# A two-layer graph kernel: part of the second aggregation's row gathers done as one-hot matrix products

## The chip, the cores and the metric

One Trainium2 chip, one of its NeuronCores. The metric is the device time of one execution of the whole kernel, in microseconds (us). Engines are named as in the profile: PE is TensorE, DVE is VectorE, ACT is ScalarE, POOL is GpSimd, SP is SyncE.

## The reference, cut to what matters

6,250 nodes with 256 features in float32 and 200,000 edges, sorted by destination. Two layers, each with a residual. The second layer is the one that the change touches.

```python
h = relu(layernorm(x))
x = x + segment_max(relu((h[dst] - h[src]) @ theta.T + theta_b + h[src] @ phi.T + phi_b), dst)

h = relu(layernorm(x))
# here row and column change places: the sum runs over src, the rows read are those of dst
msg  = edge_weight[:, None] * h[dst]
aggr = segment_sum(msg, src) + (1 + eps) * h
y = relu(relu(aggr @ W1 + b1) @ W2 + b2)
out = x + (y - mean(y)) * scale * rsqrt(var(y) + 1e-10) + offset
```

## The kernel before, in words

**Data.** The 6,250 nodes are 49 blocks of 128 (`NB`), held in SBUF as `x_sb` and `a_sb` (128 partitions x 49 x 256). The 200,000 edges lie as 128 partitions of 1,563 columns (`CP`): partition p holds edges 1563p to 1563p+1562, and one column is 128 edges, one in each partition.

**First stage.** A table of transformed rows is built in HBM (`table_b`), then POOL gathers the source rows of one column after another by indirect DMA (line 464) and DVE folds them by a running maximum (line 1141). Beside it a sorting network reorders the edges by source (lines 1020 to 1106).

**Between the stages.** The result of layer one gets its layer norm; `a_sb` receives `h @ W1` for all nodes (line 662), so that layer two can sum rows that are already multiplied by W1, and SP stores it to HBM as `table_hw` (line 356). The sorted list comes back as `idx1` (node number of the row to read, an integer in each of 1,563 columns) and `weight`.

**Second stage.** This is the part that the change touches. The columns go in `NBATCH` = 392 batches: 390 of 4 columns, then one of 2 and one of 1. Every engine has its own loop over the batches:

- POOL (loop at line 501): for batch n it waits until ACT has weighted batch n-4, then issues one indirect DMA for each column, which reads 128 rows of 1 KB from `table_hw` into a ring of 16 column slots, `gring`.
- ACT (loop at line 667): waits for the DMAs of batch n and for DVE's fold of batch n-2, multiplies each of the four columns by its edge weight (line 672) from `gring` into PSUM, and signals `weighted`. Then, in 196 of the batches, it counts one piece of the list (`count_piece`).
- DVE (loop at line 1225): waits for `weighted`, folds the four columns into a running segmented sum (line 1232) in `sring`, signals `folded`. Small jobs stand behind the folds: making the matrices for the search (lines 971, 977), `own_made` at line 1245, which turns `a_sb` into `(1 + eps) * a_sb + b1`, and `offset_added` at line 1248.
- SP (`store_states`, line 380) stores the folded columns of each batch to HBM.
- PE has one other duty here: `find_piece` (line 755), 196 float32 products of a 128x128 matrix with 512 columns of the list (28 in every fourth). They pick the list rows in which each node's last edge is to be found. They write by turns to two PSUM banks, `found0` and `found1`; ACT counts each piece. `t, part = divmod(n, 6)` spreads the 49 x 4 pieces over the first 294 batches.

The order of work on each engine is that of the program text; there is no planner. All waits are on semaphores. After the stage, `mend` and `nodes` (one gather for each of the 49 blocks) and the final products follow.

**A float32 product in the trace.** One `pe.matmul` or one `find_piece` in float32 leaves two MATMUL records and two LDWEIGHTS records; a transpose leaves one of each. So `product_pair` (line 722: two blocks, two products each) shows as x8, `turn_pair` (line 717: four transposes) as x4.

Of the kernel before, what the change touches and what calls it, by code (L numbers as in the profile page):

```python
# [5 lines left out]
F32 = mybir.dt.float32  # L6
# [12 lines left out]
RECORDS_AT = 8  # L19
LIST_AT = 8  # L20
# [59 lines left out]
def two_gnn_layers(nc, x, src, dst, edge_weight, theta_w, theta_b, phi_w, phi_b,  # L80
# [24 lines left out]
    assert 3 * NB + 8 <= len(UNITS) and 6 * NB + 8 <= NBATCH  # L105
# [24 lines left out]
    with ctx:  # L130
# [77 lines left out]

        rows_in = gring[:, 0:2 * RING, :]
# [13 lines left out]
        mm = [partner[:, 0:512], partner[:, 512:1024]]  # L223

# [45 lines left out]
        b2_loaded, b2_split = sem("b2_loaded"), sem("b2_split")  # L270
        weighted, own_made, offset_added = sem("weighted"), sem("own_made"), sem("offset_added")
# [51 lines left out]
        def landed_upto(n):  # L323

            return 16 * sum(len(BATCHES[i]) for i in range(n % SLOTS, n + 1, SLOTS))
# [84 lines left out]
        def _(pool):  # L410
# [90 lines left out]
            for n in range(NBATCH):  # L501
                if n >= SLOTS:
                    pool.wait_ge(weighted, n - SLOTS + 1)
                pool.sem_inc(waited, 1)
                for k in BATCHES[n]:
                    pool.indirect_dma_start(  # L506
                        gring[:, k % SPAN, :], None, table_hw,
                        bass.IndirectOffsetOnAxis(ap=idx1[:, k:k + 1], axis=0)).then_inc(gathered[1][n % SLOTS], 16)
# [5 lines left out]
        def _(act):  # L514
# [29 lines left out]
            def count_piece(l, t, m):  # L544

                q = 4 * t + m
                act.wait_ge(row_found[l], q + 1)
                w = PIECE if m < 3 else LAST_PIECE
                piece = found[q % 2][:, 0:w]
                last = act.activation(piece, piece, ACT.Sign, bias=node_half[:, t:t + 1], scale=-1.0,  # L550
                                      accum_out=signs[:, t, m:m + 1])
                if m == 3:
                    last = act.activation(after_row[:, t:t + 1], found[q % 2][:, w:w + 1], ACT.Copy)
                last.then_inc(counted[l], 1)
# [112 lines left out]
            for n in range(NBATCH):  # L667
                act.wait_ge(gathered[1][n % SLOTS], landed_upto(n))
                if n >= 2:
                    act.wait_ge(folded[1], BATCHES[n - 2][-1] + 1)  # L670
                for s, k in enumerate(BATCHES[n]):
                    last = act.activation(weighted_row(n, s), gring[:, k % SPAN, :], ACT.Copy,  # L672
                                          scale=weight[:, k:k + 1])
                last.then_inc(weighted, 1)
                t, part = divmod(n, 6)
                if t < NB and 2 <= part < 6:
                    count_piece(1, t, part - 2)
# [26 lines left out]
        def _(pe):  # L704
# [51 lines left out]
            def find_piece(l, t, m):  # L756
# [3 lines left out]
                if q >= 2:  # L760
                    pe.wait_ge(counted[l], q - 1)
                lo = 1 + m * PIECE
                w = PIECE if m < 3 else LAST_PIECE + 1
                pe.matmul(found[q % 2][:, 0:w], pick[:, t % 2, :], listf[:, lo:lo + w], start=True, stop=True)\  # L764
# [87 lines left out]
            for t in range(NB):  # L852
                for m in range(4):
                    find_piece(1, t, m)
            shift_counts(1)
# [23 lines left out]
        def _(dve):  # L879
# [345 lines left out]
            for n in range(NBATCH):  # L1225
# [17 lines left out]
                if t < NB and part == 3:  # L1243
# [3 lines left out]
                if t < NB and part == 5:  # L1247
                    dve.tensor_tensor(x_sb[:, t, :], x_sb[:, t, :], off_rows[:, :], ALU.add).then_inc(offset_added, 1)
                if n == 6 * NB + 2:
                    count_up(1)  # L1250
                if n == 6 * NB + 5:
                    last_edges(1, P * CP)
                if n == 6 * NB + 7:
                    split_b2()
# [64 lines left out]
```

## Time and profile before

| | |
|---|---|
| median of 3 runs | 4173.49 us (4171.22 to 4173.75) |
| profiled execution, its own time | 4168.23 us |
| its span | 4166.4 us |
| PE busy / DVE busy / ACT busy / POOL busy | 1122.4 / 2628.4 / 1667.4 / 3105.8 us |
| mean granted clock of PE | 0.587 |
| DMA | 869.27 MB, mean 209 GB/s |

The page has each engine's busy time, the same in 40 slices of 104 us, and the chain of work that ended last. A digit of a slice is a tenth of it. The second stage fills the slices from the 21st on:

```profile
PE   5334444444444430000332121212121111000006
PEld 4122222222222220000220000000000000000004
DVE  6998888888888887777754444444444444433337
ACT  4344444444444442222344444444444444333335
POOL 6777777777777777777667777777777777777775
PEclk8556666665665665555665555555555555555558
```

PEclk is the granted clock in tenths of 2.4 GHz. Between DMA issues POOL shows a short idle time of 0.30 us, booked as "issue": it waits for nothing there that the profile shows.

### The profile page before, as it was taken

The page shows a single profiled execution, that of the slowest core. Times are in us where ns is not written, and L with a number is a line of the kernel's source. Part 1 is how long each engine was busy: PE and PEld are TensorE (multiplying, and loading weights), DVE is VectorE, ACT ScalarE, POOL GpSimd, SP SyncE. Part 2 cuts the span into 40 slices and gives each one's busy share as a digit, 9 for nine tenths or more (in the row PEclk, how much of TensorE's full clock was granted, in tenths as well). Part 3 has the DMA queues.
Part 4 walks back from the last instruction along what each step waited for, and adds up shares of the span by engine and source line. Part 5 has one row for each costly group of instructions (what it writes and reads, how often), then busy time and mean ns, then how long its engine had stood idle before and what let it go on. Part 6 is the DMA issues. An engine that isn't in the chain of part 4 may idle for free.

```text
span 4166.4 us, 23711 instructions
## 1 busy us (share of the span) xinstructions
PE 1122.4 (27%) x3099; PEld 637.5 (15%) x3099; DVE 2628.4 (63%) x5192; ACT 1667.4 (40%) x3657; POOL 3105.8 (75%) x3252
## 2 busy tenths in 40 slices
PE   5334444444444430000332121212121111000006
PEld 4122222222222220000220000000000000000004
DVE  6998888888888887777754444444444444433337
ACT  4344444444444442222344444444444444333335
POOL 6777777777777777777667777777777777777775
PEclk8556666665665665555665555555555555555558
DMA  8666666666666666666656666666666666666664
GB/s 253 203 214 208 214 209 209 210 213 211 210 213 210 213 214 205 210 204 204 208 181 210 210 208 210 211 211 210 209 209 210 211 211 210 209 209 210 211 210 148
DMA packets 305245, 869.27 MB, mean 209 GB/s; under 512 B 66199, under 2 KB 101182, under 8 KB 305086
## 3 DMA queue, kind: packets, MB, share of 16 engines
q0 software_dynamic: 155328, 424.91, 34.8%
q1 hardware_dynamic: 145981, 439.54, 29.1%
q10 hardware_dynamic: 3776, 3.31, 0.2%
q14 instruction: 134, 1.09, 0.1%
q8 instruction: 26, 0.43, 0.0%
HBM read 436.55 MB, written 430.94 MB: 208 GB/s over the span
## 4 chain that ended last, share of the span: by engine, by line
POOL 50%; issue 27%; DVE 12%; DMA 8%; PE 1%; ACT 1%; SPq 0%; DVEq 0%; POOLq 0%; ACTq 0%
POOL gring L506 33%; POOL gring L464 16%; DMA gring<-table_b,src_i 6%; DVE sring L1141 5%; DVE valbuf L1102 2%; DVE valbuf L1106 1%; DVE swap L1087 1%; PE partner L722 1%; DVE bn L908 1%; DMA table_b<-rows_n 0%; DMA gring<-table_hw,keybuf 0%; POOL gring L489 0%; DMA gring<-states,last_i 0%; DVE sring L1189 0%; SPq L348 0%
## 5 line engine op out<-in xcount | busy, mean ns | idle before, releaser
L506 POOL DMA_INDIRECT gring<-table_hw,keybuf x1563 | 1477.9, 946 | 495.9 <-issue 473.1
L464 POOL DMA_INDIRECT gring<-table_b,src_i x1514 | 1468.4, 970 | 466.0 <-issue 424.7
L1141 DVE SCALAR_TENSOR_TENSOR sring<-sring,keep,gring 128x256 f32<-128x256 f32 x1514 | 724.3, 478 | 298.8 <-DMA gring<-table_b,src_i 274.4
L764 PE MATMUL found<-listf,pick 128*128 128x512 f32 (+1 forms) x784 | 471.8, 742 | 1189.8 <-DVE pick L977 1027.7
L1232 DVE SCALAR_TENSOR_TENSOR sring<-sring,valbuf,swap 128x256 f32<-128x256 f32 x781 | 375.3, 481 | 596.1 <-ACT swap L672 573.1
L672 ACT ACTIVATE swap<-gring,valbuf 128x256 f32<-128x256 f32 x781 | 325.7, 462 | 587.6 <-DMA gring<-table_hw,keybuf 587.5
L1232 DVE SCALAR_TENSOR_TENSOR sring<-sring,valbuf,partner 128x256 f32<-128x256 f32 x392 | 188.3, 480 | 530.9 <-ACT side_mm L672 523.7
L764 PEld LDWEIGHTS found<-listf,pick 128*128 128x128 f32 x784 | 189.8, 274 | 1476.3 <-DVE pick L977 1033.9
L672 ACT ACTIVATE partner<-gring,valbuf 128x256 f32<-128x256 f32 x392 | 171.0, 468 | 599.2 <-DMA gring<-table_hw,keybuf 599.2
L572 ACT ACTIVATE valbuf<-valbuf 128x1664 f32<-128x1664 f32 x171 | 271.7, 1589 | 314.8 <-DVE valbuf L1106 314.6
L568 ACT ACTIVATE partner<-keybuf 128x832 f32<-128x832 f32 (+3 forms) x173 | 148.6, 860 | 504.0 <-DVE keybuf L1096 422.1
L550 ACT ACTIVATE found<-found,node_half 128x512 f32<-128x512 f32 (+1 forms) x392 | 213.4, 544 | 196.2 <-PE found L764 192.6
L1102 DVE COPY_PREDICATED valbuf<-swap,valbuf 128x832 f32<-128x832 int32 (+3 forms) x173 | 226.2, 1309 | 0.0
L1106 DVE COPY_PREDICATED valbuf<-swap,valbuf 128x832 f32<-128x832 int32 (+3 forms) x173 | 225.5, 1305 | 0.0
L717 PE MATMUL found<-ident,sring 128*128 128x128 f32 x298 | 51.6, 298 | 607.6 <-DVE sring L1232 464.9
L1232 DVE SCALAR_TENSOR_TENSOR sring<-sring,valbuf,side_mm 128x256 f32<-128x256 f32 x390 | 187.6, 481 | 13.9
L722 PE MATMUL side_mm<-wb_t,hst 128*128 128x256 f32 x196 | 95.1, 636 | 337.3 <-ACT hst L587 337.3
L1087 DVE TENSOR_TENSOR swap<-keybuf,partner 128x832 f32<-128x832 f32 (+3 forms) x173 | 170.4, 986 | 9.9 <-ACT partner L568 9.7
L1092 DVE TENSOR_TENSOR keybuf<-keybuf,partner 128x832 f32<-128x832 f32 (+3 forms) x173 | 168.8, 977 | 0.0
L1096 DVE TENSOR_TENSOR keybuf<-keybuf,partner 128x832 f32<-128x832 f32 (+3 forms) x173 | 168.8, 976 | 0.0
L672 ACT ACTIVATE side_mm<-gring,valbuf 128x256 f32<-128x256 f32 x390 | 166.8, 457 | 0.0
L807 PE MATMUL partner<-ident,keybuf 128*128 128x128 f32 x286 | 66.2, 407 | 363.7 <-DVE keybuf L1096 362.2
(174 smaller groups left out, 2032.8 us busy)
## 6 DMA issues: line engine op xcount, KB each, us to landing
states<-sring SPq DMA_DIRECT2D x780, 512.0 KB, 3.0
gring<-table_hw,keybuf POOLq DMA_INDIRECT x1563, 3.1
gring<-table_b,src_i POOLq DMA_INDIRECT x1514, 2.9
table_b<-rows_n SPq DMA_DIRECT2D x24, 256.0 KB, 5.6
table_hw<-a_sb SPq DMA_DIRECT2D x24, 256.0 KB, 2.5
out_x<-sring SPq DMA_DIRECT2D x24, 256.0 KB, 2.1
x_sb<-in_x SPq DMA_DIRECT2D x6, 896.0 KB, 14.0
gring<-states,last_i POOLq DMA_INDIRECT x98, 3.2
```

The source lines that it names most:

```text
L464: pool.indirect_dma_start(gring[:, SLOT_OF[k], :], None, table_b, bass.IndirectOffsetOnAxis(ap=src_i[:, k:k + 1], axis=0)).then_inc(gather ...
L506: pool.indirect_dma_start(gring[:, k % SPAN, :], None, table_hw, bass.IndirectOffsetOnAxis(ap=idx1[:, k:k + 1], axis=0)).then_inc(gathered ...
L550: last = act.activation(piece, piece, ACT.Sign, bias=node_half[:, t:t + 1], scale=-1.0, accum_out=signs[:, t, m:m + 1])
L572: act.activation(moved[:, :], vals[:, :], ACT.Copy).then_inc(vals_copied, 1)
L672: last = act.activation(weighted_row(n, s), gring[:, k % SPAN, :], ACT.Copy, scale=weight[:, k:k + 1])
L764: pe.matmul(found[q % 2][:, 0:w], pick[:, t % 2, :], listf[:, lo:lo + w], start=True, stop=True)\
L1087: last = dve.tensor_tensor(scratch(swap, at, width, length), lo, scratch(partner, at, width, length), ALU.is_gt)
L1092: last = dve.tensor_tensor(hi, lo, scratch(partner, at, width, length), ALU.max)
L1102: last = dve.copy_predicated(m_hi, scratch(swap_i, at, width, length), v_lo)
L1106: last = dve.copy_predicated(m_lo, scratch(swap_i, at, width, length), v_hi)
L1141: dve.scalar_tensor_tensor(sring[:, k % SPAN, :], sring[:, (k - 1) % SPAN, :], keep0[:, k:k + 1], row, ALU.add, ALU.max).then_inc(folded[0 ...
L1232: dve.scalar_tensor_tensor(sring[:, k % SPAN, :], sring[:, (k - 1) % SPAN, :], keep1[:, k:k + 1], weighted_row(n, s), ALU.mult, ALU.add)\
```

## The change

Two constants are new, `ROUND = 20` and `ROUNDS = 16`. Of every 20 batches the last one (batches 20, 40, ..., 320) is no longer gathered by DMA. There are 16 such batches of 4 columns, 64 columns of 1,563. Their rows are picked out of `a_sb` by PE: for each of the 49 node blocks a 128x512 matrix holds a 1 where the node number of edge e (one of 4 x 128) equals the node of that partition, and four float32 products of 128x128 with 128x256 add the block's rows into PSUM (`picked_row`, two banks). Over 49 blocks that gives 196 products for a round and 3,136 in all.

How the parts of a round r lie in the loops:

- Batch 20r+1: behind its folds DVE writes `edge_node` (node numbers plus 0.5) and `diag`, four 128x128 diagonal matrices of them. PE multiplies them by ones into `spread_ps` (PSUM): every partition now has all 512 node numbers of the picked batch.
- Batch 20r+2: ACT copies `spread_ps` into SBUF (`spread`), behind its weighting.
- Batches 20r+2 to 20r+18 (17 batches): behind the folds DVE makes 2 or 3 one-hot matrices in each, comparing `spread` with `node_half`, into a ring of three (`onehot`, in the SBUF of `src_i`). It waits until PE has used the one made three before. PE does four products for each, waiting for `onehot_made`.
- Batch 20r+20: ACT waits for all 49 blocks (`onehot_used`) and weights straight out of PSUM. PE begins the next round's first product only when this batch is weighted.

POOL skips the picked batches. `find_piece` and `count_piece` of this layer now use one PSUM bank, `found1`, because `found0` holds `spread_ps`; each find waits for the count before it, and the finds are spread over the batches in PE's new loop. `own_made` moves behind the last round (batches 330 to 378), since `a_sb` must stay as it is until then, and three small jobs move from batches 296 to 301 to batches 325 to 329.

```diff
@@ -17,6 +17,8 @@
...
 RECORDS_AT = 8
+ROUND = 20
+ROUNDS = 16
 LIST_AT = 8
...
@@ -102,7 +104,19 @@
...
     assert ENDS[0] % BATCH == 0 and CP <= SC and PFULL == P - 1 and 0 < PREST and TAIL + 2 * BATCH <= CP
-    assert 3 * NB + 8 <= len(UNITS) and 6 * NB + 8 <= NBATCH
+    assert 3 * NB + 8 <= len(UNITS)
+    PICKED = {ROUND * (r + 1): r for r in range(ROUNDS)}
+    ROUNDS_END = ROUND * ROUNDS + 4
+    assert 6 * NB <= ROUNDS_END and ROUNDS_END + NB + 8 <= NBATCH and ROUND * ROUNDS < ENDS[0] // BATCH
+    def picked_blocks(n):
+        r, i = divmod(n - 2, ROUND)
+        if not (0 <= r < ROUNDS and i < ROUND - 3):
+            return 0, range(0)
+        return r, range(NB * i // (ROUND - 3), NB * (i + 1) // (ROUND - 3))
 
...
@@ -206,6 +220,10 @@
...
 
+        onehot = [src_i[:, 512 * n:512 * (n + 1)].bitcast(F32) for n in range(3)]
+        diag, edge_node = keep0[:, 0:512], keep0[:, 512:512 + BATCH]
         rows_in = gring[:, 0:2 * RING, :]
...
@@ -221,6 +239,12 @@
...
         mm = [partner[:, 0:512], partner[:, 512:1024]]
+        spread_ps, spread = found0, keep0[:, 516:516 + 512]
+        picked_ps = [side_tp[:, 0:512], partner[:, 0:512]]
+        def picked_row(s):
+            return picked_ps[s // 2][:, s % 2 * D:(s % 2 + 1) * D]
 
...
@@ -268,6 +292,8 @@
...
         b2_loaded, b2_split = sem("b2_loaded"), sem("b2_split")
+        diag_made, node_spread, onehot_made, onehot_used = (sem(n) for n in ("diag_made", "node_spread", "onehot_made", "onehot_used"))
+        spread_copied = sem("spread_copied")
         weighted, own_made, offset_added = sem("weighted"), sem("own_made"), sem("offset_added")
...
@@ -322,7 +348,7 @@
...
 
-            return 16 * sum(len(BATCHES[i]) for i in range(n % SLOTS, n + 1, SLOTS))
+            return 16 * sum(len(BATCHES[i]) for i in range(n % SLOTS, n + 1, SLOTS) if i not in PICKED)
 
...
@@ -499,6 +525,8 @@
...
             for n in range(NBATCH):
+                if n in PICKED:
+                    continue
                 if n >= SLOTS:
...
@@ -546,11 +574,12 @@
...
                 w = PIECE if m < 3 else LAST_PIECE
-                piece = found[q % 2][:, 0:w]
+                bank = found1 if l else found[q % 2]
+                piece = bank[:, 0:w]
                 last = act.activation(piece, piece, ACT.Sign, bias=node_half[:, t:t + 1], scale=-1.0,
...
                 if m == 3:
-                    last = act.activation(after_row[:, t:t + 1], found[q % 2][:, w:w + 1], ACT.Copy)
+                    last = act.activation(after_row[:, t:t + 1], bank[:, w:w + 1], ACT.Copy)
                 last.then_inc(counted[l], 1)
...
@@ -665,13 +694,22 @@
...
             for n in range(NBATCH):
-                act.wait_ge(gathered[1][n % SLOTS], landed_upto(n))
+                if n in PICKED:
+                    act.wait_ge(onehot_used, NB * (PICKED[n] + 1))
+                else:
+                    act.wait_ge(gathered[1][n % SLOTS], landed_upto(n))
                 if n >= 2:
...
                 for s, k in enumerate(BATCHES[n]):
-                    last = act.activation(weighted_row(n, s), gring[:, k % SPAN, :], ACT.Copy,
-                                          scale=weight[:, k:k + 1])
+                    row = picked_row(s) if n in PICKED else gring[:, k % SPAN, :]
+                    last = act.activation(weighted_row(n, s), row, ACT.Copy, scale=weight[:, k:k + 1])
                 last.then_inc(weighted, 1)
+                r, i = divmod(n - 2, ROUND)
+                if i == 0 and r < ROUNDS:
+                    act.wait_ge(node_spread, r + 1)
+                    if r:
+                        act.wait_ge(onehot_made, NB * r)
+                    act.activation(spread, spread_ps[:, 0:512], ACT.Copy).then_inc(spread_copied, 1)
                 t, part = divmod(n, 6)
...
@@ -757,11 +795,14 @@
...
                     pe.wait_ge(picked[l], t + 1)
-                if q >= 2:
+                if l and q:
+                    pe.wait_ge(counted[l], q)
+                elif q >= 2:
                     pe.wait_ge(counted[l], q - 1)
...
                 w = PIECE if m < 3 else LAST_PIECE + 1
-                pe.matmul(found[q % 2][:, 0:w], pick[:, t % 2, :], listf[:, lo:lo + w], start=True, stop=True)\
+                bank = found1 if l else found[q % 2]
+                pe.matmul(bank[:, 0:w], pick[:, t % 2, :], listf[:, lo:lo + w], start=True, stop=True)\
                     .then_inc(row_found[l], 1)
...
@@ -849,9 +890,28 @@
...
             pe.matmul(side_tp[:, 0:P], ones[:, :], gate_rows[:, :], start=True, stop=True).then_inc(gate_spread[1], 1)
-            for t in range(NB):
-                for m in range(4):
+            for n in range(NBATCH):
+                t, m = divmod(n - 1, 6)
+                if 0 <= t < NB and m < 4:
                     find_piece(1, t, m)
+                r, i = divmod(n - 1, ROUND)
+                if i == 0 and r < ROUNDS:
+                    pe.wait_ge(diag_made, r + 1)
+                    if r:
+                        pe.wait_ge(spread_copied, r)
+                    pe.matmul(spread_ps[:, 0:512], ones[:, :], diag, start=True, stop=True).then_inc(node_spread, 1)
+                r, some = picked_blocks(n)
+                for t in some:
+                    pe.wait_ge(onehot_made, NB * r + t + 1)
+                    if t == 0 and r == 0:
+                        pe.wait_ge(gate_made[1], 1)
+                    elif t == 0:
+                        pe.wait_ge(weighted, ROUND * r + 1)
+                    for s in range(BATCH):
+                        last = pe.matmul(picked_row(s), onehot[(NB * r + t) % 3][:, s * P:(s + 1) * P], a_sb[:, t, :],
+                                         start=(t == 0 and s % 2 == 0), stop=(t == NB - 1 and s % 2 == 1))
+                    last.then_inc(onehot_used, 1)
             shift_counts(1)
...
@@ -1240,17 +1300,38 @@
...
                     pick_of(1, t)
-                if t < NB and part == 3:
+                if t < NB and part == 5:
+                    dve.tensor_tensor(x_sb[:, t, :], x_sb[:, t, :], off_rows[:, :], ALU.add).then_inc(offset_added, 1)
+                r, i = divmod(n - 1, ROUND)
+                if i == 0 and r < ROUNDS:
+                    columns = BATCHES[ROUND * (r + 1)]
+                    chain(dve.tensor_scalar(edge_node, idx1[:, columns[0]:columns[-1] + 1], 0.5, None, ALU.add))
+                    if r:
+                        dve.wait_ge(node_spread, r)
+                    for s in range(BATCH):
+                        last = dve.tensor_scalar(diag[:, s * P:(s + 1) * P], ident[:, :], edge_node[:, s:s + 1], None, ALU.mult)
+                    last.then_inc(diag_made, 1)
+                r, some = picked_blocks(n)
+                for t in some:
+                    q = NB * r + t
+                    if t == 0:
+                        dve.wait_ge(spread_copied, r + 1)
+                    if q >= 3:
+                        dve.wait_ge(onehot_used, q - 2)
+                    dve.tensor_scalar(onehot[q % 3], spread, node_half[:, t:t + 1], None, ALU.is_equal)\
+                        .then_inc(onehot_made, 1)
+                t = n - ROUNDS_END - 6
+                if 0 <= t < NB:
+                    if t == 0:
+                        dve.wait_ge(onehot_used, NB * ROUNDS)
                     dve.wait_ge(rows_stored[t // 2 % RING], stored_upto(1, t // 2))
...
                         .then_inc(own_made, 1)
-                if t < NB and part == 5:
-                    dve.tensor_tensor(x_sb[:, t, :], x_sb[:, t, :], off_rows[:, :], ALU.add).then_inc(offset_added, 1)
-                if n == 6 * NB + 2:
+                if n == ROUNDS_END + 1:
                     count_up(1)
-                if n == 6 * NB + 5:
+                if n == ROUNDS_END + 3:
                     last_edges(1, P * CP)
-                if n == 6 * NB + 7:
+                if n == ROUNDS_END + 5:
                     split_b2()
```

## Rows read from the trace of the kernel before

**Rows 1.** The page: the chain that ended last, by line, then costliest groups.

```profile
POOL 50%; issue 27%; DVE 12%; DMA 8%; PE 1%; ACT 1%; SPq 0%; DVEq 0%; POOLq 0%; ACTq 0%
L506 POOL DMA_INDIRECT gring<-table_hw,keybuf x1563 | 1477.9, 946 | 495.9 <-issue 473.1
```

**Rows 2.** One line's instructions, L506: duration ns min/median/max, first and last start.

```profile
L506 POOL DMA_INDIRECT gring<-table_hw,keybuf x1563: 942/946/1086, 2113.5 to 4066.2; - x196
DMA to landing us min/median/max: 2.6/3.1/4.1
```

**Rows 3.** Stretches of 100 us: busy time by engine, granted clock, DMA share, GB/s.

```profile
core 0: us, PE busy (x) PEld busy (x) DVE busy (x) ACT busy (x) POOL busy (x), PEclk, DMA share, GB/s
2300.00:2400.00 100.00, 18.59 (x25) 6.98 (x26) 42.48 (x94) 40.79 (x108) 75.63 (x81) 0.55 0.65 212
3700.00:3800.00 100.00, 0.00 (x0) 0.00 (x0) 38.45 (x80) 33.36 (x80) 75.63 (x81) 0.50 0.65 210
```

**Rows 4.** The timeline around batch weighting: start, us, what; in brackets the idle before.

```profile
2300.95 0.95 POOL L506 DMA_INDIRECT gring<-table_hw,keybuf  x1 [0.30 <-issue]
2302.20 0.95 POOL L506 DMA_INDIRECT gring<-table_hw,keybuf  x1 [0.30 <-ACT side_mm L672]
2303.89 0.28 DVE L971 TENSOR_SCALAR pick_low<-iota_f,low 128x128 f32<-128x128 f32 x1
2305.00 1.67 ACT L672 ACTIVATE swap<-gring,valbuf 128x256 f32<-128x256 f32 x4 [3.14 <-DMA gring<-table_hw,keybuf]
2306.76 2.03 DVE L1232 SCALAR_TENSOR_TENSOR sring<-sring,valbuf,swap 128x256 f32<-128x256 f32 x4 [2.58 <-ACT swap L672]
2309.10 5.19 PE L764 MATMUL found<-listf,pick 128*128 128x512 f32 x6 [21.01 <-DVE pick L977]
2312.14 0.19 ACT L550 ACTIVATION_READ_ACCUMULATOR found<-found,node_half 128x1 f32 x1
2316.58 0.63 ACT L550 ACTIVATE found<-found,node_half 128x512 f32<-128x512 f32 x1
```

**Rows 5.** The timeline of PE in the first preparation: two pairs of blocks.

```profile
40.13 1.89 PE L722 MATMUL partner<-wb_t,gring 128*128 128x256 f32 x8
41.86 0.60 PE L717 MATMUL found<-ident,sring 128*128 128x128 f32 x4
42.30 1.89 PE L722 MATMUL partner<-wb_t,gring 128*128 128x256 f32 x8
44.03 0.60 PE L717 MATMUL found<-ident,sring 128*128 128x128 f32 x4
```

**Rows 6.** Short stretches, columns as in rows 3: the granted clock.

```profile
34.00:36.00 2.00, 2.00 (x8) 1.73 (x7) 1.73 (x8) 1.23 (x4) 1.58 (x2) 0.50 0.78 256
40.00:42.00 2.00, 2.00 (x13) 1.74 (x12) 1.47 (x8) 1.66 (x4) 1.70 (x2) 1.00 0.82 235
2309.00:2312.00 3.00, 2.90 (x4) 1.17 (x4) 0.33 (x2) 2.04 (x5) 2.29 (x3) 0.50 0.79 265
2312.00:2314.00 2.00, 2.00 (x4) 0.62 (x2) 1.64 (x4) 0.33 (x2) 1.49 (x2) 0.53 0.45 131
```

**Rows 7.** DVE's comparisons with a column: duration ns min/median/max.

```profile
L958 DVE TENSOR_SCALAR keybuf<-listf x2: 1033/1072/1111, 100.2 to 2110.3; 128x1563 f32<-128x1563 f32 x2
L971 DVE TENSOR_SCALAR pick_low<-iota_f,low x98: 273/281/437, 118.4 to 3563.7; 128x128 f32<-128x128 f32 x98
```

**Rows 8.** The timeline of the first stage: L1062 and L1071 beside POOL, first and last.

```profile
117.41 0.98 POOL L464 DMA_INDIRECT gring<-table_b,src_i  x1 [0.30 <-issue]
117.47 0.59 DVE L1062 TENSOR_SCALAR keybuf<-keybuf 128x832 f32<-128x832 f32 x1
1813.83 0.68 DVE L1071 TENSOR_SCALAR keybuf<-keybuf 128x1024 f32<-128x1024 f32 x1
1813.93 1.41 POOL L464 DMA_INDIRECT gring<-table_b,src_i  x1 [0.30 <-issue]
```

**Rows 9.** The timeline of PE in the last stage, two kinds of product by turns.

```profile
4104.82 1.13 PE L722 MATMUL partner<-wa_t,gring 128*128 128x256 f32 x4
4105.79 0.27 PE L875 MATMUL partner<-b_parts,b_pick 128*128 128x256 bf16 x1
4105.90 1.03 PE L722 MATMUL partner<-wa_t,gring 128*128 128x256 f32 x4
```

## The prediction, made before the changed kernel ran

> **What bounds the kernel now.** I read the chain of waits first. POOL's indirect DMAs hold half of the chain and "issue" another 27%, and the second stage's DMAs at L506 are the largest group, 1563 of them [rows 1]. Then the line itself: each lasts 946 ns, the shortest 942, and from the first start to the last it is 1952.7 us over 1562 steps, **1.250 us each** [rows 2]. POOL issues at an even pace and waits for nobody. The stretches say the same: in 100 us POOL issues 81 times whether PE works (2300 to 2400) or not (3700 to 3800), and DVE and ACT are about 40% busy [rows 3]. The timeline shows the order in a batch: four issues take 5.00 us, the rows land 3.1 us after issue [rows 2], ACT weights in 1.67 us, DVE folds in 2.03 us [rows 4]. So a batch costs 5.00 us and 20 batches 100.0 us, set by POOL. POOL may run four batches ahead. The batch whose first DMA goes out at 2302.20 is weighted from about 2310; four batches before it was done at about 2291.7 (2305.00 + 1.67, less three batches). POOL thus has 10.5 us in hand.
>
> **What the change takes away.** 64 of the 1563 issues: 64 x 1.250 = 80.0 us, if POOL stays the bound. A round of 20 batches then costs POOL 19 x 5.00 = 95.0 us.
>
> **What it adds on PE.** 16 rounds of 196 float32 products, 128x128 by 128x256. Exactly this shape is in the trace: eight records start at 40.13 and the next kind at 41.86 [rows 5], so a record costs 0.216 us and a product, two records, 0.433 us. That is at a granted clock of 1.00 (2.4 GHz) [rows 6], and the eight weight loads are hidden. One node block is four products, 1.73 us; a round is 49 x 1.73 = **84.8 us**. At a clock of 0.50 (1.2 GHz) it is twice that: the six 512-wide find records in 5.19 us [rows 4] are 0.865 us each, against 0.433 us at full clock by the width.
>
> A round's products may start behind the folds of batch 20r+2 and must end before batch 20r+20 is weighted. In this window lie also 16 batches of finds, two thirds of a piece in each: 8 wide ones of 0.86 us and 2.7 narrow ones of about 0.2 us, 7.4 us (the last round has none). And the clock: after idling PE is granted 0.50, as from 2309 to 2312, and 0.53 over the next 2 us [rows 6], so some 4 us pass at half speed before it rises, which costs 2 us at most. PE has done the spread product shortly before, so I take 1 us. The window is then 84.8 + 7.4 + 1.0 = 93.2 us, in which PE never idles: when DVE goes back to its folds two blocks are still to be done, 3.46 us, longer than four folds and one comparison (2.03 + 0.48 us).
>
> **What it adds between rounds.** Nothing of the next round can start until the picked batch is weighted, and the steps stand in a row. From PE's last product: to ACT 0.3; weighting of batch 20r+20, 1.7; a count in two of three batches (0.63 + 0.19 us [rows 4]), 0.5; weighting of the next, 1.7; its folds, 2.1; on DVE the node numbers (a tiny operation, about 0.15) and four 128x128 diagonals of 0.28 us as L971 [rows 7], 1.3; the spread product, 512 wide at the low clock, and its way to ACT, 2.0; ACT's copy of 512 columns, about as long as the 0.63 us of its 512-wide count, 0.7; the first one-hot matrix, 0.5. The sum is **10.8 us** in which PE only does the spread and a find or two.
>
> So PE needs 93.2 + 10.8 = 104 us for 20 batches, POOL 95.0, and before it was 100.0. PE becomes the bound, and the chain through DVE, ACT and PE is late next.
>
> **The other edits.** The one-hot comparison is 128x512 float32 in SBUF with a column as the scalar. L971 (128 wide) takes 0.281 us and L958 (1563 wide) 1.033 us without disturbance [rows 7]; the slope is 0.524 ns a column, so 512 columns cost 0.48 us (bounds 0.28 and 1.03). 784 of them are 380 us on DVE: per batch 2.9 x 0.48 = 1.4 us beside 2.03 us of folds and below 0.5 us of the rest, 3.9 of 5 us. DVE holds it, and while PE is the bound DVE only waits longer. What stands behind its waits for `onehot_used` are the next folds; their lateness is PE's lateness, already in the sum. The single find bank makes PE wait for the count before; ACT is at that count while PE is still busy with blocks, so nothing (bounds 0 and 0.82 us for each of 196 counts, 161 us if every one were bare). `own_made` and the three small jobs move under batches in which DVE is 38% busy [rows 3]: nothing; bare they would be 49 x 0.48 = 24 us. Fewer DMAs: they only make room, nothing.
>
> POOL beside DVE's two-port work: in the first stage 18 wide tensor-scalar operations on float32 in SBUF ran beside POOL's issues. The first left POOL's 0.98 us, the last came with 1.41 us, 0.46 above the median [rows 8]; the 0.28 us ones of L971 left POOL at 0.95 [rows 4]. I take 0.13 us for each one-hot matrix, nearer to the undisturbed end, bounds 0 and 0.46. That is 49 x 0.13 = 6.4 us a round, POOL at 101.4 us, still below 104: hidden. At 0.46 us POOL needs 117.5 us and is the bound.
>
> The Trainium skill ("SBUF — State Buffer", section "Who interferes with whom") has a harder rule: a DVE operation in a two-port mode takes the port pair that GpSimd needs, and the other one blocks for the whole instruction. By it every one-hot matrix would stop POOL for its 0.48 us. Rows 4 and 8 agree only in part. By the rows the sum stays with PE; by the rule it is the fourth rival below.
>
> **The sum**, from the end of weighting batch 2 to the end of weighting batch 320. Before: 318 x 5.00 = 1590. After: folds and first one-hot 2.6; products 16 x 84.8 = 1357; finds 15 x 7.4 = 111, less 2 since they end at batch 294; clock 16; 15 turns between rounds x 10.8 = 162; from the last product to the end of weighting 2.0. Together 1649, **59 us more**. Then POOL's head start comes back: it had been held at batch 324 and issues it at once when batch 320 is weighted, where before it did so 10.5 us after that. Net **+49 us** (59 - 10.5). The profiled execution took 4168.2 us (span 4166.4), 5.3 us below the median of the runs; 4168.2 + 49 = 4217, on the median 4173.5 + 49 = 4222.
>
> **The rivals.**
>
> 1. *PE isn't the bound* (faster). It decides below 95 us a round: the blocks would have to fit into 95.0 - 10.8 - 8.4 = 75.8 us, 1.55 us each or 0.193 us a record, or the turn be half hidden. For it: POOL has 10.5 us in hand, about one turn. Against: the hand is used up in the first rounds and doesn't grow while PE needs more than 95. Price: -80 us, 4093; with 0.13 us on POOL for each one-hot matrix (784 x 0.13 = 102) up to +22, so 4093 to 4195. Chance 0.14 (0.11 clearly faster).
> 2. *PE loses a little at each block* (slower still). Each block waits for a semaphore, and its first weight load stands bare. In the last stage the four records from 4104.82 and one bf16 product reach 4105.90, 1.08 us for 0.87 + 0.11 [rows 9]: 0.1 us lost where the kind changes. At 0.1 to 0.15 us a block: 784 x 0.1 to 0.15 = 78 to 118 us more, 4300 to 4340. Against: rows 5 show no loss between groups that also wait. Chance 0.11.
> 3. *The clock falls inside the windows.* Fully at 1.2 GHz the blocks cost another 1357 us, 5580. Against: PE is never idle there, and under such work the rows show 1.00. Chance 0.02.
> 4. *POOL is stopped by each comparison*, by the whole 0.48 us: -80 + 784 x 0.48 = 376, so +296, 4470. Against: the L971 rows. Chance 0.03.
>
> The forecast, PE as the bound with a full clock, has 0.70; its own range is 4180 to 4283, from a turn of 9 to 13 us (15 x -1.8 to +2.2, so -27 to +33) and from 0.214 to 0.221 us a record (6272 records: -13 to +31).
>
> **How the numbers follow.** The predicted time is 4222. The range 4168 to 4320 leaves out rival 1's clearly faster part and the far ends of rivals 2 to 4. What a measurement can tell from no change is about 0.2%, 8 us. Faster 0.12 (rival 1, and a little of the forecast's low end); the same 0.06 (rival 1 with POOL's lengthening, and the forecast's low end); slower 0.82.
>
> **What would show it.** In the profile after: MATMUL records of `a_sb` with `onehot`, 6272 of them, starting 0.216 us apart, PEclk near 1.0 from 2110 to about 3760; POOL's idle time before L506 booked to ACT's weighting instead of "issue"; about 104 us from one picked batch to the next in rounds 1 to 14 and a gap of about 11 us in PE's blocks at each turn; comparisons of 0.48 us; 1.250 us a column, as before, behind batch 324. It is wrong if the rounds take 95 to 100 us, if the PE records are further apart than 0.22 us, or if the issues at L506 are longer than 1.1 us in the mean.

## The result, and the profile after

The changed kernel takes **4244.0 us** (median of 4 runs, 4240.05 to 4246.94) against 4173.2 us before: ratio 1.017, 95% interval 1.0152 to 1.0188. That is 70.8 us more; 49 us more were predicted. The profiled execution took 4240.05 us with a span of 4238.2 us, 71.8 us above that of before in both.

First the page: the chain that ended last, by engine and by line, and the costliest groups that are new or changed.

```profile
PE 39%; POOL 22%; issue 16%; DVE 13%; DMA 7%; ACT 2%; SPq 0%; DVEq 0%; ACTq 0%; POOLq 0%
L534 POOL DMA_INDIRECT gring<-table_hw,keybuf x1499 | 1456.4, 972 | 587.9 <-issue 434.7
L912 PE MATMUL side_tp<-a_sb,src_i 128*128 128x256 f32 x3136 | 829.1, 388 | 7.2 <-DVE src_i L1321 7.2
L912 PE MATMUL partner<-a_sb,src_i 128*128 128x256 f32 x3136 | 815.1, 383 | 0.0
L1321 DVE TENSOR_SCALAR src_i<-keep,node_half 128x512 f32<-128x512 f32 x784 | 398.3, 511 | 509.9 <-PE partner L912 492.7
```

In [rows 1] POOL held half of the chain and PE 1%. Now PE holds 39% and POOL 22%, and 33 of PE's 39% are the picked products at L912. DVE waits 492.7 us for a buffer that PE has to free. Next, who made POOL wait inside the rounds (engine, line, what it waited for: us in total, times, longest):

```profile
POOL gring L534 <- issue: 342.7, 1118, 2.0
POOL gring L534 <- ACT side_mm L705: 85.3, 34, 6.2
POOL gring L534 <- ACT swap L705: 47.6, 41, 3.6
```

Before, POOL waited for nobody; now 75 issues stood 133 us behind ACT's weighting, up to 6.2 us at a time (some 22 us of it are the usual 0.30 us between two issues). The stretches (busy time by engine, granted clock, DMA share, GB/s), to be read beside [rows 3]:

```profile
2300.00:2400.00 100.00, 92.72 (x396) 76.22 (x395) 60.16 (x135) 39.46 (x108) 72.00 (x74) 0.95 0.60 197
3000.00:3100.00 100.00, 92.46 (x394) 75.38 (x394) 60.21 (x136) 40.41 (x110) 68.96 (x71) 0.95 0.57 190
4000.00:4100.00 100.00, 0.00 (x0) 0.00 (x0) 45.54 (x99) 33.36 (x80) 75.63 (x81) 0.50 0.65 210
```

POOL issues 71 to 74 times in 100 us where it was 81, PE is busy for over 92 us, and behind the rounds (last line) the old pace of 81 is back. Last the turn between the first two rounds, out of the timeline (start, us, what, idle before):

```profile
2225.29 1.03 PE L912 MATMUL partner<-a_sb,src_i 128*128 128x256 f32 x4
2226.36 0.81 ACT L705 ACTIVATE partner<-side_tp,valbuf 128x256 f32<-128x256 f32 x2 [7.11 <-PE partner L912]
2228.46 1.69 ACT L705 ACTIVATE swap<-gring,valbuf 128x256 f32<-128x256 f32 x4
2230.24 2.03 DVE L1292 SCALAR_TENSOR_TENSOR sring<-sring,valbuf,swap 128x256 f32<-128x256 f32 x4 [0.22 <-ACT swap L705]
2232.52 0.92 DVE L1312 TENSOR_SCALAR keep<-ident,keep 128x128 f32<-128x128 f32 x4
2233.50 2.08 PE L903 MATMUL found<-keep,ones 128*128 128x512 f32 x2 [0.56 <-DVE keep L1312]
2235.61 0.60 ACT L712 ACTIVATE keep<-found 128x512 f32<-128x512 f32 x1 [3.21 <-PE found L903]
2236.24 0.88 DVE L1321 TENSOR_SCALAR src_i<-keep,node_half 128x512 f32<-128x512 f32 x2 [0.86 <-ACT keep L712]
2237.38 2.05 PE L912 MATMUL side_tp<-a_sb,src_i 128*128 128x256 f32 x4
2239.23 1.91 PE L912 MATMUL partner<-a_sb,src_i 128*128 128x256 f32 x4
2242.80 1.03 PE L912 MATMUL side_tp<-a_sb,src_i 128*128 128x256 f32 x4
2243.67 1.03 PE L912 MATMUL partner<-a_sb,src_i 128*128 128x256 f32 x4
```

Each step stands behind the one before: the picked batch (2226.36), the next weighting, its folds, the diagonals, the spread, the copy, the comparison. PE's last product ended at 2226.32 and the next one starts at 2237.38, 11.1 us later. The first eight records take 3.6 us at half clock; from 2242.80 four records take 0.865 us, 0.216 each, as in [rows 5].

Every third turn is 2 us longer, and it shows a wait that this first turn has only in small. The end of the turn before round 3, from the spread on:

```profile
2445.81 1.91 PE L903 MATMUL found<-keep,ones 128*128 128x512 f32 x2
2448.25 0.66 ACT L579 ACTIVATE found<-found,node_half 128x512 f32<-128x512 f32 x1
2448.39 0.88 DVE L1321 TENSOR_SCALAR src_i<-keep,node_half 128x512 f32<-128x512 f32 x2 [1.52 <-ACT keep L712]
2449.08 2.08 PE L805 MATMUL found<-listf,pick 128*128 128x512 f32 x2 [1.36 <-ACT found L579]
2450.95 1.91 PE L912 MATMUL side_tp<-a_sb,src_i 128*128 128x256 f32 x4
```

The first one-hot matrix is ready at about 2448.9 (two comparisons in 0.88 us from 2448.39), but in PE's order a find stands ahead of the first picked product. That find waits for ACT's count (2448.25), because the finds now share one bank, and then runs at half clock. The picked product starts at 2450.95, 2.07 us after its matrix was ready.

### The profile page after: what moved, and what is told of

It is laid out like the page before. It is cut to its first block, busy times and chain, and to the rows that moved or that the text cites. A ratio compares the mean times of both kernels' runs of the same rounds, so it can differ in the third digit from the quotient of the medians.

```text
span 4238.2 us, 37196 instructions
## 1 busy us (share of the span) xinstructions
PE 2423.4 (57%) x9403; PEld 1822.5 (43%) x9403; DVE 3008.7 (71%) x6056; ACT 1665.9 (39%) x3673; POOL 3086.2 (73%) x3188
## 4 chain that ended last, share of the span: by engine, by line
PE 39%; POOL 22%; issue 16%; DVE 13%; DMA 7%; ACT 2%; SPq 0%; DVEq 0%; ACTq 0%; POOLq 0%
PE side_tp L912 17%; PE partner L912 16%; POOL gring L490 16%; DMA gring<-table_b,src_i 6%; POOL gring L534 5%; DVE sring L1201 5%; PE found L805 3%; DVE valbuf L1162 2%; DVE valbuf L1166 1%; DVE sring L1292 1%; PE partner L760 1%; DVE swap L1147 1%; PE found L903 1%; POOL gring L515 1%; DMA table_b<-rows_n 1%
## 5 line engine op out<-in xcount | busy, mean ns | idle before, releaser
L534 POOL DMA_INDIRECT gring<-table_hw,keybuf x1499 | 1456.4, 972 | 587.9 <-issue 434.7
L912 PE MATMUL side_tp<-a_sb,src_i 128*128 128x256 f32 x3136 | 829.1, 388 | 7.2 <-DVE src_i L1321 7.2
L912 PE MATMUL partner<-a_sb,src_i 128*128 128x256 f32 x3136 | 815.1, 383 | 0.0
L1321 DVE TENSOR_SCALAR src_i<-keep,node_half 128x512 f32<-128x512 f32 x784 | 398.3, 511 | 509.9 <-PE partner L912 492.7
L912 PEld LDWEIGHTS side_tp<-a_sb,src_i 128*128 128x128 f32 x3136 | 604.9, 194 | 154.5 <-issue 60.3
L912 PEld LDWEIGHTS partner<-a_sb,src_i 128*128 128x128 f32 x3136 | 604.1, 193 | 84.9
L805 PE MATMUL found<-listf,pick 128*128 128x512 f32 (+1 forms) x784 | 383.1, 598 | 73.4 <-DVE pick L1037 39.2
L805 PEld LDWEIGHTS found<-listf,pick 128*128 128x128 f32 x784 | 161.8, 225 | 232.1 <-ACT found L579 133.9
L755 PEld LDWEIGHTS found<-ident,sring 128*128 128x128 f32 x298 | 36.4, 150 | 482.0 <-DVE sring L1292 320.0
L1162 DVE COPY_PREDICATED valbuf<-swap,valbuf 128x832 f32<-128x832 int32 (+3 forms) x173 | 226.9, 1313 | 0.0
```

What stands on the lines that cost most here:

```text
L534: pool.indirect_dma_start(gring[:, k % SPAN, :], None, table_hw, bass.IndirectOffsetOnAxis(ap=idx1[:, k:k + 1], axis=0)).then_inc(gathered ...
L805: pe.matmul(bank[:, 0:w], pick[:, t % 2, :], listf[:, lo:lo + w], start=True, stop=True)\
L912: last = pe.matmul(picked_row(s), onehot[(NB * r + t) % 3][:, s * P:(s + 1) * P], a_sb[:, t, :], start=(t == 0 and s % 2 == 0), stop=(t == ...
L1162: last = dve.copy_predicated(m_hi, scratch(swap_i, at, width, length), v_lo)
L1321: dve.tensor_scalar(onehot[q % 3], spread, node_half[:, t:t + 1], None, ALU.is_equal)\
```

## The experiments

All times are medians of at least four runs, beside runs of the kernel before on the same chip: 4169.2 us with e1 to e4, 4168.9 us with e5, e8, e10 and e11, 4168.5 us with e6 and e12. The changed kernel's 4244.0 us were measured beside 4173.2 us and not again with the experiments, so a difference "to the changed kernel" below is uncertain by some 4 us.

**e1: the edits without the rounds.**

```diff
-    PICKED = {ROUND * (r + 1): r for r in range(ROUNDS)}
+    PICKED, LIVE_ROUNDS = {}, 0
...
-                if i == 0 and r < ROUNDS:
+                if i == 0 and r < LIVE_ROUNDS:
```

The second pair stands three times, for ACT, PE and DVE; `picked_blocks` makes the same test, and `own_made` no longer waits for the last round.

> The changed kernel without its rounds: all 1563 columns are gathered by DMA again, and no one-hot matrix, spread or picked product is made. What stays of the change is the single bank for the finds, their place in PE's loop, own_made and the three small jobs behind batch 324. Theory (the other edits are free, PE's products are the whole loss): 4173 us, within 8 us of the kernel before, L534 at 946 ns in the mean. Rival (the single find bank, which makes PE wait for each count, or the moved jobs cost something): 10 to 160 us more, visible as idle time of POOL booked to ACT's weighting.

Measured 4170.2 us, ratio 1.0001 (0.9992 to 1.0011). With no rounds beside them, the single find bank and the moved jobs cost nothing. The run doesn't show what the bank costs inside a turn. The page has the old line back:

```profile
L534 POOL DMA_INDIRECT gring<-table_hw,keybuf x1563 | 1478.0, 946 | 496.0 <-issue 474.6
```

**e2: half of each picked product.**

```diff
-    pe.matmul(picked_row(s), onehot[...], a_sb[:, t, :], ...)
+    w = D if t == 0 else P
+    pe.matmul(picked_row(s)[:, 0:w], onehot[...], a_sb[:, t, 0:w], ...)
```

> Leaves out half of the picked products' width: from the second node block on, each product has 128 moving columns instead of 256 and so does half the columns of the picked rows (the picked rows are thus incomplete). A node block costs PE 0.87 us instead of 1.73, everything else is unchanged. Theory (PE is the bound of the changed kernel): PE needs some 65 us a round, POOL takes over as the bound; -80 us for the 64 issues, plus 0.05 us of lengthening for each of 784 one-hot matrices (the mean of L534 rose from 945 to 977 ns in the rounds), so 4132 us, 4093 to 4195. Rival 1 (the turn between rounds or DVE's waits, not PE's width, make the loss): stays near 4240. Rival 2 (each comparison stops POOL for its whole 0.48 us): near 4470.

Measured 4134.1 us, ratio 0.9917 (0.99 to 0.9933), 110 us below the changed kernel. Only PE's products were made smaller; DVE's and ACT's work, the waits between rounds and their order are the same. So with the turn as it is (12.4 us in the mean here), it is the width of PE's products that lifts PE above POOL. POOL again waits for nobody (its waits inside the rounds):

```profile
POOL gring L534 <- issue: 368.3, 1209, 0.3
POOL gring L534 <- ACT side_mm L705: 2.7, 9, 0.3
POOL gring L534 <- ACT swap L705: 0.9, 3, 0.3
```

**e3: as e2, compared out of PSUM.**

```diff
-    act.activation(spread, spread_ps[:, 0:512], ACT.Copy).then_inc(spread_copied, 1)
...
-    dve.tensor_scalar(onehot[q % 3], spread, node_half[:, t:t + 1], None, ALU.is_equal)
+    dve.tensor_scalar(onehot[q % 3], spread_ps[:, 0:512], node_half[:, t:t + 1], None, ALU.is_equal)
```

> As e2 (the same half of the products left out), and DVE compares straight out of the PSUM bank of the spread node numbers; ACT's copy of it is gone. Only one operand of the comparison is in SBUF now, it should take about 0.69 us (as DVE's 512-wide copies out of PSUM do) instead of 0.49. Theory (what lengthens POOL's issues is DVE's two-port comparison out of SBUF): POOL is undisturbed, L534 at 946 ns, 4173 - 80 = 4093 us. Rival (the lengthening has another cause, such as PE's reads or DVE being busier): L534 stays near 975 ns and the time stays at e2's or above, since DVE has 160 us more to do.

Measured 4088.6 us, ratio 0.9809 (0.9792 to 0.9825), 80.6 us below the kernel before: the full price of 64 issues. Against e2 DVE's comparison is longer (744 ns for 481) and the kernel 45.6 us faster. The two pages, e2 first:

```profile
L534 POOL DMA_INDIRECT gring<-table_hw,keybuf x1499 | 1461.7, 975 | 476.5 <-issue 452.4
```

```profile
L534 POOL DMA_INDIRECT gring<-table_hw,keybuf x1499 | 1417.8, 946 | 475.8 <-issue 447.2
```

With the comparison out of SBUF POOL's issues are 43.9 us longer in sum, out of PSUM they have the old 946 ns. That is 0.056 us for each of 784 comparisons by the pages, 0.058 by the times. How it is spread shows in the shortest, median and longest issue, e2 first:

```profile
L534 POOL DMA_INDIRECT gring<-table_hw,keybuf x1499: 942/946/1301, 2113.8 to 4030.9; - x188
L534 POOL DMA_INDIRECT gring<-table_hw,keybuf x1499: 940/946/1122, 2113.0 to 3986.2; - x188
```

The median issue of e2 is not longer at all: in its rounds 245 of 1204 issues last over 980 ns, the longest 0.36 us above the median. The comparison suffers too (466 to 735 ns in e2, 740 to 753 in e3).

**e4: the changed kernel, compared out of PSUM.** The diff is that of e3 on full products.

> The changed kernel with full products, but DVE compares straight out of PSUM, without ACT's copy (undoes the second half of the change's description alone). Theory (PE is the bound and POOL's lengthening is hidden): the time moves only by the turn between rounds, where ACT's copy and its wait (about 0.8 us) go and the first comparison takes 0.2 us more, 15 x -0.6 = -9 us: 4235 us. Rival 1 (POOL's lengthening by the two-port comparison is part of the loss): 30 to 40 us less, near 4205. Rival 2 (DVE is too busy with 0.69 us comparisons): 4260 or more.

Measured 4224.8 us, ratio 1.0133 (1.0116 to 1.015), 19 us below the changed kernel; between the two profiled executions it is 15.8 us. POOL's issues are at 947 ns, yet most of the 45 us doesn't come: it was hidden behind PE. The turns became 0.9 us shorter in the mean of 15 (the first three 10.1, 10.2 and 11.5 us for 11.1, 10.6 and 13.2), which is 14 of the 15.8 us. That is more than the 0.6 us expected for the copy, and more than half of it comes in the third turn: there ACT's copy also stood ahead of the count that PE's find waits for.

**e5: PE kept at work in the turns.**

```diff
+        diag_free = listf[:, 1:513]
...
+                if 1 <= r < ROUNDS and i == 0 or r < ROUNDS - 1 and i in (ROUND - 2, ROUND - 1):
+                    pe.wait_ge(spread_copied, r + (i > 0))
+                    for _ in range(3 if i == 0 else 2):
+                        pe.matmul(spread_ps[:, 0:512], ones[:, :], diag_free, start=True, stop=True)
```

> The changed kernel with filler products in each turn between rounds: 2 + 2 + 3 float32 products of 512 columns into the free spread bank, behind the finds of batches 20r+19, 20r+20 and ahead of the wait for the diagonals in 20r+21. Their result is overwritten. They keep PE working, so that its granted clock need not fall. Theory (the term that I mis-sized is the clock: the last round's window, without finds, took 87.0 us for 84.7 us of records, so 2.4 us a round instead of 1.0): the turn's spread product at full clock and a window without a slow start, 15 x (2.4 + 0.9) = -50 us, 4190 us, the granted clock in the rounds near 1.00. Rival (the windows are longer for another reason, as the finds or waits): the clock rises but the time stays at 4235 or above, or the fillers delay the finds and counts and it becomes slower.

Measured 4218.7 us, ratio 1.0116 (1.0099 to 1.0133): half of the 50 us expected. The granted clock did what it was to do in all rounds but the last. The two kernels' stretches of the rounds, the changed one first:

```profile
2130.00:3770.00 1640.00, 1539.77 (x6550) 1260.86 (x6549) 1007.93 (x2238) 640.84 (x1709) 1164.68 (x1193) 0.95 0.60 196
```

```profile
2130.00:3770.00 1640.00, 1602.61 (x6867) 1296.10 (x6868) 1019.22 (x2272) 647.37 (x1726) 1178.14 (x1210) 1.00 0.61 199
```

The windows of PE's blocks, read from the timeline (first product to last of each round), went from 93.5 to 92.0 us in the mean of 16, which is 24 us, 1.6 us a round instead of 2.4. The turns didn't become shorter (11.4 us in the mean in both): the spread ran at full clock, but in two of three turns it started 1.3 to 4.7 us later behind the fillers. And in every third round the start at full clock runs short of matrices, which gives 0.9 us back; this line of e5 shows it:

```profile
2242.39 1.13 PE L917 MATMUL side_tp<-a_sb,src_i 128*128 128x256 f32 x4 [0.49 <-DVE src_i L1326]
```

The last round went only from 87.0 to 86.6 us, because its clock fell all the same, as this stretch near its start (3692.06) shows:

```profile
3694.00:3696.00 2.00, 2.00 (x6) 1.63 (x5) 1.91 (x5) 1.01 (x3) 1.62 (x2) 0.52 0.67 195
```

The steps from one record to the next tell the clock apart from waits: 0.216 us at full clock, 0.427 at half. In the changed kernel 4 to 12 steps at the start of each round but the first are of the second kind, in e5 none but 7 in the last round.

**e8: the turn taken apart.**

```diff
     def picked_blocks(n):
...
+        r = (n + 1) // ROUND
+        first, end = max(2, ROUND * r - 1), ROUND * r + ROUND - 2
...
+    def spread_round(n):
...
+        r, i = divmod(n, ROUND)
+        return r + 1 if i == ROUND // 2 and r + 1 < ROUNDS else None
...
                 if n in PICKED:
+                    if PICKED[n] + 1 < ROUNDS:
...
+                        act.activation(spread, spread_ps[:, 0:512], ACT.Copy).then_inc(spread_copied, 1)
                     act.wait_ge(onehot_used, NB * (PICKED[n] + 1))
```

The diagonals and the spread of round r+1 are made in batch 20r+10, ACT copies the spread before it waits for `onehot_used`, and the blocks of a round lie in batches 20r-1 to 20r+17.

> The changed kernel (20 batches a round, 16 rounds) with the turn taken apart: DVE makes the diagonals and PE the spread of the next round in the middle of the round, ACT copies it just before it weights the picked batch, and DVE makes the first one-hot matrices of the next round behind batch 20r+19; the round's blocks lie in batches 20r-1 to 20r+17. In the turn only ACT's wait and weighting of the picked batch are left, about 2.1 us instead of 11.4. Theory (the serial turn is what puts PE above POOL): PE needs about 92.5 + 2.1 = 95 us, POOL 95.0 + 49 x 0.058 = 97.8 us (0.058 us for each comparison out of SBUF, from e2 against e3), so POOL is the bound: 4169 - 80 + 45 = 4134 us. Rival (PE's products alone are too much whatever the turn): 4200 or more.

Measured 4124.7 us, ratio 0.9893 (0.9877 to 0.991), 119 us below the changed kernel with all products kept. Windows of 94.1 us, turns of 1.7 to 3.7 us, 96.8 us a round in the mean of a cycle of three. The expectation made POOL the bound at 97.8 us; its issues last 965 ns in the mean here, which by the same sum gives it 96.8 us too. The two are level, and with 37% of the chain PE's and 23% POOL's it isn't shown that POOL is the bound.

**e10 and e11: the same with the comparison out of PSUM, 20 x 16 and 21 x 15.** The edit is that of e8 with that of e3; the spread product is PE's first work behind the last block.

> As e8, and DVE compares straight out of PSUM: diagonals in the middle of the round, the spread product as PE's first work behind the last block, DVE's comparison of 0.75 us right behind it, beside ACT's weighting of the picked batch. No ACT copy. Both costs are gone: the turn (2 us) and POOL's lengthening. Theory: PE 93.4 + 2.1 = 95.5 us a round, POOL 95.0, so 4169 - 80 + some 8 = 4097 us, faster than both kernels by more than 70 us. Rival (DVE, with 0.75 us x 2.6 comparisons and 2.03 us of folds a batch, or the wait of DVE behind batch 20r+19 holds up the folds): 4110 to 4160.

> As e10 with 21 batches a round and 15 rounds (60 columns picked). PE has 100.0 us of POOL's time for the same 95.5 to 96 us. Theory (in e10 PE and POOL are about equal): POOL is the bound with 4.5 us of room, 60 x 1.250 = -75 us, 4094 us, within 8 us of e10. Rival (another chain bounds e10): e11 differs from e10 by more than 10 us.

Measured 4099.3 us (0.9832, 0.9815 to 0.9848) and 4095.4 us (0.9825, 0.9808 to 0.9841). At 20 batches a round PE (windows of 93.2, turns of 1.7 to 3.2, 95.6 us) stands 0.6 us above POOL's 95.0. At 21 PE has room and POOL waits for nobody; it holds 45% of the chain, and PE 6%.

**e6: only the two constants.**

```diff
-ROUND = 20
-ROUNDS = 16
+ROUND = 22
+ROUNDS = 15
```

> The changed kernel with two constants changed: 22 batches a round, 15 rounds, 60 columns picked instead of 64. PE's work for a round stays the same, POOL has two batches more. Theory (a race of two sums): PE 93.5 + 0.9 for more finds + turn 11.4 = 106 us, POOL 21 x 5.00 + 49 x 0.058 = 107.8 us, before 110.0; so POOL is again the bound and 15 x -2.2 = -33 us: 4136 us, faster than both. Rival (the turn also stops POOL, whatever the room): slower than 4169.

Measured 4125.3 us, ratio 0.9896 (0.9879 to 0.9912). The same code, 4 columns fewer, is 119 us faster than the changed kernel. Its page:

```profile
L534 POOL DMA_INDIRECT gring<-table_hw,keybuf x1503 | 1451.8, 966 | 477.7 <-issue 449.6
```

966 ns against 946: 1503 x 0.020 = 30 us of lengthening, 0.041 us for each of 735 comparisons. -75 + 30 = -45 us; measured -43.2.

**e12: e6 and the comparison out of PSUM.**

> As e6, and DVE compares out of PSUM as in e4 (no ACT copy). POOL is not lengthened any more, 105.0 us a round, and PE's turn is 1 us shorter, 94.4 + 10.4 = 104.8 us: both about equal. Theory: 60 x 1.250 = -75 us, less some 5: 4099 us, as fast as e10 and e11 without their reordering. Rival (DVE with 0.75 us comparisons, or the head start of POOL of 10.5 us doesn't cover the turn of 10.4): 4110 to 4150.

Measured 4095.3 us, ratio 0.9823 (0.9807 to 0.984), 73.2 us below the kernel before and as fast as e11 without its reordering. Of the versions at 4095 us it is the simplest, and all of them beat both kernels. POOL's waits inside its rounds are nearly all of the kind "issue" again:

```profile
POOL gring L534 <- issue: 368.8, 1205, 2.0
POOL gring L534 <- ACT side_mm L705: 9.1, 27, 1.2
POOL gring L534 <- ACT swap L705: 6.7, 22, 0.3
```

## Why the prediction was right, and by how much it missed

**The mechanism.** PE became the bound with its products at full clock, and POOL stood still behind the picked batch. The chain, POOL's waits and DVE's waits for PE say so, and e2 shows it: smaller products alone gave 110 us back. Of the signs named, the rounds came every 105.3 us for 104, and the granted clock over them was 0.95, not near 1.0: the turns ran at half clock.

**The record's price, 0.216 us:** held, 0.216 (four records from 2242.80 to 2243.67). 6272 records, as foreseen. The whole sum stands on a price that the kernel before had on its page for the same shape at the same clock.

**The turn, 10.8 us:** measured 11.4 in the mean of 15; it goes in a cycle of three, 11.0, 10.6 and 13.2 us, by where the finds fall. 15 x 0.6 = 9 us too little. The term that failed is the single find bank, which I put at nothing since "ACT is at that count while PE is still busy with blocks". That holds inside the windows, where PE has no idle time behind a count. In the turn it doesn't: a find that waits for its count stands ahead of the first picked product, and PE starts that product 0.5 to 0.6 us late in one turn of three and 2.0 us late in another, 11 us in all. Where the turn fell to 1.7 to 3.7 us (e8), 119 us went with it.

**The window, 93.2 us:** measured 93.5 in the mean, last round without finds included. I had summed 1482 us for the sixteen windows (1357 + 109 + 16), measured 1496. The finds cost 106 us (109 taken) and the blocks 1354. The term that was mis-sized is the round's start at the low clock: 33 us where I took 16. The last round, which has no finds, shows it; ACT's copies place it:

```profile
L712 ACT ACTIVATE keep<-found x16: 597/597/598, 2132.5 to 3713.6; 128x512 f32<-128x512 f32 x16
3714.78 2.07 PE L912 MATMUL side_tp<-a_sb,src_i 128*128 128x256 f32 x4 [1.21 <-DVE src_i L1321]
3800.78 1.03 PE L912 MATMUL partner<-a_sb,src_i 128*128 128x256 f32 x4
```

From 3714.78 to 3801.81 it took 87.0 us for 392 records, 84.7 us at 0.216. The first ten steps from record to record take 4.42 us where ten of 0.216 take 2.16, so nearly all of the excess is the low clock; the matrices were ready in time. Here my step failed: I halved my own bound of 2 us because the spread product should count as a warm-up, but it ran at half clock itself (2.08 us for two records), a single short find followed it, and the first blocks began at half clock all the same. e5 confirms it: with PE kept at work the starts of all rounds together cost 10 us instead of 33, and that is the 24 us by which its windows are shorter.

**The sum** from the first picked product (2134.81) to the last (3801.81) is 1667 us, where 1357 + 109 + 16 + 162 = 1644 was predicted: 14 us from the windows, 9 from the turns. These are the 23 us by which the profiled execution (+71.8) exceeds the forecast (+49). POOL's head start of 10.5 us came back as foreseen: 1672 - 1590 = 82 us at batch 320 (1667 and both ends), 71.8 at the end.

**POOL beside the comparisons.** Hidden behind PE, as said; I took 0.13 us, and it is 0.058 (e2 against e3) or less (e6). The rival in which each comparison stops POOL for its whole 0.48 us (4470) is excluded. For the changed kernel that made no difference, for the better versions it decides: 4125 with the copy in SBUF, 4095 without. The Trainium skill ("SBUF — State Buffer", section "Who interferes with whom") has the rule that a DVE operation in a two-port mode and a GpSimd operation shut each other out, the later one for the whole instruction of the first. The runs agree in direction: a comparison out of SBUF lengthens issues, one out of PSUM doesn't. In size they show an eighth of the 0.48 us in the mean of e2 and no single issue longer by more than 0.36 us. That the port pair is the reason is the page's account; the runs vary only where the operand lies.

**The free edits:** the moved jobs are shown free by e1. The single bank is free there too, but not in the turns, as said above; no run gave the finds their second bank back beside the rounds. Comparison on DVE: predicted 0.48 us, median 0.486.

**The rivals.** "PE isn't the bound" is excluded by e2; its deciding point, 95 us a round, was right: e8 (96.8) and e10 (95.6) come near it by the turn and gain 44 and 70 us on the kernel before. "PE loses a little at each block": excluded, the records follow each other at 0.216 us over block borders. "The clock falls inside the windows": no, 1.00 from 2242 on.

What stays open: why 0.041 us for each comparison in e6 and 0.056 in e2. The phase of the comparisons against POOL's issues may be the reason; no run varied it alone.

## What to carry to other kernels

Work moved off a bound engine has to fit into the other engine's cycle with everything that the hand-over costs: add the serial steps between rounds to the busy time, and ask what stands ahead of the first step in each engine's order. Here 84.8 us of products and 8.4 of other work fitted into 95 us, and an 11 us turn didn't; two constants (22 x 15 for 20 x 16) turned a loss of 71 us into a gain of 43. Then ask what hid behind the wrong bound: the comparison out of SBUF cost nothing until PE was no longer last, and 30 us after. And an edit shown free without the rounds (e1) isn't thereby free in them: the shared bank cost 11 us of turns.

## What the runs showed of the hardware

- A comparison of 512 float32 columns out of PSUM (744 ns, e3) lets the whole kernel run faster than the same out of SBUF (481 ns, e2), 4088.6 against 4134.1 us, because POOL issues its indirect DMAs undisturbed (946 against 975 ns).
- Weight loads of 128x128 float32 (190 ns, 6272 of them) were hidden behind the products (216 ns each) although every product had a new matrix.
- A record of 256 float32 columns took 0.216 us at a granted clock of 1.00 and 0.427 us at 0.50. Keeping the clock at 1.00 through the turns (e5; 0.95 over the rounds before) shortened the windows by 24 us in all; the fillers that did it gave nothing in the turns, where they delayed the spread.
